# First score stage of a graph network: VectorE operations over two groups of slots, and two mask planes formed on GpSimd

## The edit

In the first layer's score stage groups 0 and 1, and groups 2 and 3, are each taken by one VectorE operation for the hidden values and one for the logits, which needs the PSUM banks as one tensor, and group 6 at an offset in bank 2. The copy of the row sums now stands between the first pair's hidden operation and its logits. VectorE makes the top mask plane only; GpSimd subtracts to make the other two, ahead of its gather. The order of the other operations of VectorE changes as shown.

```diff
--- before.py
+++ after.py
@@ -200,6 +200,8 @@
         yv_at = OHW // 4
         yv = [extra[:, yv_at + k * 512:yv_at + (k + 1) * 512] for k in range(3)]
         assert yv_at + 3 * 512 <= TS
+        yv_pair = extra[:, yv_at:yv_at + 960]
+        yv_one = extra[:, yv_at + 960:yv_at + 960 + 448]
         plb = sb("plb", [P, NPL * C], BF16)
         xg = sb("xg", [P, XT * C])
         ixb = sb("ixb", [P, XT], I32)
@@ -255,7 +257,8 @@
         s_or32 = extra[:, yv_at + 512:yv_at + 512 + XS * P]
         s_m4 = sb("s_m4", [P, XS, NPL + 1])
 
-        banks = [ctx.enter_context(nc.psum_tensor(f"bank{i}", [P, 512], F32)) for i in range(8)]
+        bank_all = ctx.enter_context(nc.psum_tensor("bank", [P, 8 * 512], F32))
+        banks = [bank_all[:, i * 512:(i + 1) * 512] for i in range(8)]
         z_banks, sum_bank = banks[0:7], banks[7]
 
         sorted_d = nc.dram_tensor("sorted_keys", [NF // C, C], F32, kind="Internal").ap()
@@ -419,7 +422,8 @@
 
         def bank_of(g, first):
 
-            return z_banks[SHARES.get(g, g) if first else g]
+            bank = SHARES.get(g, g) if first else g
+            return z_banks[bank][:, C:] if first and bank == 2 else z_banks[bank]
 
         def turn_to(j):
             return sum_bank[:, P:P + 3 * P] if j % 2 else z_banks[NG - 1][:, 0:4 * P]
@@ -723,13 +727,23 @@
                     wait_alone(pool, ix_ready, t + 1)
                 gather(xg[:, k * C:(k + 1) * C], table_d, ixb[:, k:k + 1], xg_in)
 
+            def lower_masks(n):
+                wait_alone(pool, mask_steps, value(pool, n * 3 + 2))
+                nc.gpsimd.tensor_tensor(mk[:, :, 1], mk[:, :, 0], mk_upper[:, :, 0], ALU.subtract).then_inc(mask_steps, 1)
+                wait_alone(pool, mask_steps, value(pool, n * 3 + 3))
+                nc.gpsimd.tensor_tensor(mk[:, :, 2], mk[:, :, 1], mk_upper[:, :, 1], ALU.subtract).then_inc(mk_ready, 1)
+
             def gathers_for_edges(layer, first):
                 def block_of_rows(t, n, R, late):
+                    if first and late:
+                        lower_masks(value(pool, n - 1))
                     for k in range(XT):
                         gather_extra(t, k, q_d)
                     if not late and not first:
                         nc.gpsimd.tensor_tensor(total[:], total[:], x_cur[:], ALU.add).then_inc(total_added, 1)
                 over_rows(pool, layer * (2 * NB), layer * NB, block_of_rows)
+                if first:
+                    lower_masks(NB - 1)
 
             def low_planes(t0, layer):
 
@@ -1735,6 +1749,8 @@
                     ms.wait(dve)
                     v.tensor_scalar(mask_all[:, bass.ds(R * TT, TT)], st_m[:], 0.0, 1.0, ALU.max, ALU.min)
                     ms.done(v.tensor_scalar(mk[:, :, 0], st_m[:], 0.0, 1.0, ALU.max, ALU.min))
+                    if first:
+                        return
                     ms.wait(dve)
                     ms.done(v.tensor_tensor(mk[:, :, 1], mk[:, :, 0], mk_upper[:, :, 0], ALU.subtract))
                     ms.wait(dve)
@@ -1763,6 +1779,37 @@
                     wait_alone(dve, z_used, t * NG + g + 1 + NG)
                     v.tensor_reduce(lg[:, k0:k1], tiles(yv[g % 3][:, 0:(k1 - k0) * C]), AX_X, ALU.add).then_inc(lg_done, 1)
 
+                def hidden_pair(R, g):
+                    n = len(GROUPS[g] + GROUPS[g + 1])
+                    wait_alone(dve, lg_done, R * NG + (g + NG))
+                    wait_alone(dve, z_ps, R * NG + g + 2 + NG)
+                    at = g * 512 + (C if g else 0)
+                    v.scalar_tensor_tensor(tiles(yv_pair[:, 0:n * C]), tiles(bank_all[:, at:at + n * C]), 0.0,
+                                           a2w[:].unsqueeze(1).to_broadcast([P, n, C]), ALU.max, ALU.mult).then_inc(z_used, 2)
+
+                def logits_pair(R, g):
+                    k0, k1 = CUTS[g], CUTS[g + 2]
+                    wait_alone(dve, z_used, R * NG + g + 2 + NG)
+                    v.tensor_reduce(lg[:, k0:k1], tiles(yv_pair[:, 0:(k1 - k0) * C]), AX_X, ALU.add).then_inc(lg_done, 2)
+
+                def hidden_one(R, g, to):
+                    w = len(GROUPS[g]) * C
+                    wait_alone(dve, lg_done, R * NG + (g if to is yv_one else 4) + NG)
+                    wait_alone(dve, z_ps, R * NG + g + 1 + NG)
+                    if g == NG - 1:
+                        wait_alone(dve, xg_in, R * (16 * XT) + 16 * XT)
+                        at = bank_of(g, first)[:, w - XT * C:w]
+                        v.tensor_tensor(at, at, xg[:], ALU.add).then_inc(xg_added, 1)
+                        wait_alone(dve, xg_added, R + 1)
+                    v.scalar_tensor_tensor(tiles(to[:, 0:w]), tiles(bank_of(g, first)[:, 0:w]), 0.0,
+                                           a2w[:].unsqueeze(1).to_broadcast([P, w // C, C]),
+                                           ALU.max, ALU.mult).then_inc(z_used, 1)
+
+                def logits_one(R, g, given):
+                    k0, k1 = CUTS[g], CUTS[g + 1]
+                    wait_alone(dve, z_used, R * NG + g + 1 + NG)
+                    v.tensor_reduce(lg[:, k0:k1], tiles(given[:, 0:(k1 - k0) * C]), AX_X, ALU.add).then_inc(lg_done, 1)
+
                 def make(kind, R, used):
 
                     if used is not None:
@@ -1797,25 +1844,21 @@
 
                     if late:
                         masks(value(dve, R - 1), value(dve, R - 1))
-                    hidden(R, R, 0)
-                    hidden(R, R, 1)
-                    logits(R, 0)
-                    logits(R, 1)
+                    hidden_pair(R, 0)
                     if late:
                         sums(value(dve, R - 1), value(dve, R - 1))
+                    logits_pair(R, 0)
                     next_oct(0)
                     next_oct(1)
-                    hidden(R, R, 2)
-                    hidden(R, R, 3)
-                    logits(R, 2)
+                    hidden_pair(R, 2)
                     next_ort(0)
-                    hidden(R, R, 4)
-                    logits(R, 3)
-                    logits(R, 4)
-                    hidden(R, R, 5)
-                    hidden(R, R, 6)
-                    logits(R, 5)
-                    logits(R, 6)
+                    logits_pair(R, 2)
+                    hidden_one(R, 4, yv_one)
+                    hidden_one(R, 5, yv_pair[:, 0:448])
+                    logits_one(R, 4, yv_one)
+                    logits_one(R, 5, yv_pair[:, 0:448])
+                    hidden_one(R, 6, yv_pair[:, 448:896])
+                    logits_one(R, 6, yv_pair[:, 448:896])
                     next_ort(1)
                     next_oct(2)
 
```

## The program it belongs to

```python
for l in range(3):
    f1 = relu(x[row] @ nb_W[l] + nb_b[l])
    f2 = relu(x[col] @ self_W[l] + self_b[l])
    h = relu(concat([f1, f2], axis=1) @ att1_W[l] + att1_b[l])
    log_alpha = (h @ att2_W[l] + att2_b[l])[:, 0]
    mask = clip(sigmoid(log_alpha) * (ZETA - GAMMA) + GAMMA, 0.0, 1.0)
    rowsum = segment_sum(mask, row, num_segments=n) + 1e-06
    d_inv_sqrt = clip(rowsum ** (-0.5), 0.0, 10.0)
    vals = mask * d_inv_sqrt[row] * d_inv_sqrt[col]
    x = segment_sum(vals[:, None] * x[col], row, num_segments=n)
    out = out + x
```

## Baseline

| what | us |
|---|---|
| time, median of 3 | 9671.87 (9670.36 to 9672.78) |
| the profiled execution's own time | 9671.43 |
| its span in the trace | 9669.7 |
| TensorE busy, whole span | 7864.1 (81%) |
| VectorE busy, whole span | 7867.9 (81%) |
| GpSimd busy, whole span | 3648.1 (38%) |
| 1530 to 3040, within the first score stage: TensorE / VectorE / GpSimd busy of 1510 us | 1435.95 / 1366.75 / 83.26 |
| waits from 1500 to 3100: copy of the sums (line 1745) for TensorE's row sums | 60.5 in 93 waits |
| the same: TensorE's turn (line 1136) for that copy | 33.6 in 92 waits |

### One profiled run, no edit

The page is one execution under the profiler, slowest core; times in us unless marked ns, Lnnn a source line. Parts: engine busy times, 40 slices in busy tenths (PEclk is TensorE's granted clock), DMA queues, the critical chain, the costliest instruction groups (busy, mean ns, idle before and its releaser), DMA issues. The chain is left out here.

```text
span 9669.7 us, 755118 instructions
## 1 busy us (share of the span) xinstructions
PE 7864.1 (81%) x306604; PEld 7522.7 (78%) x306604; DVE 7867.9 (81%) x14007; ACT 3113.8 (32%) x6123; POOL 3648.1 (38%) x4216
## 2 busy tenths in 40 slices
PE   0012239999997999989999799989999799959998
PEld 0012128888886999889899799979998799959998
DVE  9998159999997888877777788877777788878887
ACT  0010026666665444410000344420000244424443
POOL 0001610000000888610000688810000388848885
PEclk9755569998998999999999899999999899979997
DMA  1000127777775666567776566657777566646664
GB/s 29 0 0 10 32 88 241 239 241 240 240 241 186 177 178 178 146 191 209 207 207 203 150 178 178 178 149 207 207 209 206 157 178 178 178 113 178 178 178 111
DMA packets 983306, 1593.40 MB, mean 165 GB/s; under 512 B 249416, under 2 KB 732556, under 8 KB 982832
## 3 DMA queue, kind: packets, MB, share of 16 engines
q1 hardware_dynamic: 954058, 1563.58, 55.3%
q0 software_dynamic: 29152, 28.55, 1.7%
HBM read 1308.68 MB, written 283.01 MB: 165 GB/s over the span
## 5 line engine op out<-in xcount | busy, mean ns | idle before, releaser
L1101 PE MATMUL bank<-tab,extra 128*64 128x64 bf16 x201684 | 3602.2, 197 | 466.9 <-DMA extra<-one_hots 229.4
L1101 PEld LDWEIGHTS bank<-tab,extra 128*64 128x64 fp8e4 x201684 | 3479.6, 113 | 582.0 <-issue 554.6
L752 POOL TENSOR_TENSOR planes<-planes 128x448 f32<-128x448 f32 (+1 forms) x2744 | 2598.4, 950 | 535.7 <-DVE planes L1884 475.2
L943 ACT CAST bank<-planes 128x448 f32<-128x448 bf16 (+1 forms) x2744 | 1471.9, 545 | 1844.1 <-DVE planes L1877 1844.1
L1877 DVE TENSOR_TENSOR planes<-bank,mask_all 128x448 f32<-128x448 f32 (+2 forms) x2744 | 1668.3, 620 | 325.4 <-PE bank L1101 241.9
L1884 DVE TENSOR_TENSOR planes<-planes,bank 128x448 f32<-128x448 f32 (+1 forms) x2744 | 1710.6, 623 | 220.0 <-ACT bank L943 124.9
L1228 PE MATMUL bank<-planes,extra 128*64 128x192 bf16 x39200 | 1839.6, 248 | 14.0 <-POOL planes L752 1.9
L1228 PEld LDWEIGHTS bank<-planes,extra 128*64 128x64 fp8e4 x39200 | 1684.9, 108 | 58.5 <-issue 8.4
L682 POOL DMA_INDIRECT xg<-q_table,ixb x294 | 278.3, 947 | 3757.2 <-ACT ixb L873 2217.4
L1757 DVE SCALAR_TENSOR_TENSOR extra<-bank,a2w 128x448 f32<-128x448 f32 (+1 forms) x2058 | 1264.1, 630 | 446.7 <-PE bank L1124 409.5
L1124 PE MATMUL bank<-plb,extra 128*128 128x64 bf16 x44100 | 1519.1, 195 | 14.0 <-issue 3.1
(11 more groups left out here) (257 smaller groups left out, 4315.6 us busy)
## 6 DMA issues: line engine op xcount, KB each, us to landing
extra<-one_hots SPq DMA_DIRECT2D x1372, 352.0 KB, 3.1
extra<-one_hots SPq DMA_DIRECT2D x2156, 224.0 KB, 2.6
extra<-one_hots SPq DMA_DIRECT2D x588, 208.0 KB
one_hots<-extra SPq DMA_DIRECT2D x490, 224.0 KB, 3.7
one_hots<-extra SPq DMA_DIRECT2D x294, 352.0 KB, 4.2
work<-slot_rows_cols SPq DMA_DIRECT2D x196, 352.0 KB, 4.9
work<-slot_rows_cols SPq DMA_DIRECT2D x294, 224.0 KB, 4.7
work<-slot_rows_cols SPq DMA_DIRECT2D x98, 208.0 KB
```

The lines of the kernel that those rows point to most:

```text
L752: nc.gpsimd.tensor_tensor(tiles(yrl[:, 2, a * C:b * C]), tiles(yrl[:, 1, a * C:b * C]), upper[:, 1, a:b, :], ALU.subtract).then_inc(low_re ...
L943: nc.scalar.copy(tiles(z_banks[g][:, 0:(b - a) * C]), upper[:, 0, a:b, :]).then_inc(high_ps, 1)
L1101: mm = pe.matmul(bank[half * S:(half + 1) * S, i * C:(i + 1) * C], oct_[:, k * P + half * S:k * P + (half + 1) * S], tab[:, at:at + C], st ...
```

## Forecast, written ahead of the run

TensorE was taken to set the pace, VectorE close behind, one loop joining them; +0.7 us after the copy, +0.2 for planes, less 0.4 slack, gave about 0.45 us, times 97 +44 us: 9715 us, range 9650 to 9765.

## Timing with the edit

Slower: a run takes 0.83% more time than it did.

The changed kernel takes 9752.45 us (median of 4, 9748.72 to 9756.47) against 9672.18 us: a ratio of 1.0083 (95% interval 1.0066 to 1.0101), slower by 80 us. The profiled execution took 9748.72 us, its span is 9747.0 us. The trace of the changed kernel has line 1761 for the copy of the row sums, 1163 for the row sums, 1787 and 1793 for the paired hidden and logits operations, 1820 for the one-hots, 732 and 734 for the planes on GpSimd.

What follows compares the result with a forecast made beforehand.

Steps and rivals of the forecast that it cites:

- one loop: First score stage: row sums need the masks, their copy follows, then VectorE's rest of the block ends in the next masks.
- idle time of over 2 us ahead of the copy: VectorE, while the row sums run: it would idle over 2 us there, where it was idle only 0.64 us.
- 1.05 us of logits: First logits, put behind the copy: 1.05 us leave the shadow of the row sums and enter the loop.
- growth of the loop by 0.45 us: First score stage, per block: the loop grows by about 0.45 us once the slack is taken off.
- 44 us forecast: Whole kernel: 97 blocks at 0.45 us each make it 44 us slower.
- +0.7 us: VectorE's way from the copy to the next masks: net growth of 0.7 us a block.
- +0.2 to the planes: Lower mask planes on GpSimd: ready 0.8 us after the top plane instead of 0.6, so +0.2 us.
- -0.4 to slack: Planes ready about 0.4 us before TensorE takes up the row sums; this 0.4 us is subtracted from the growth.
- the gaps ahead of the one-hots: VectorE before the one-hots: the change gains some 0.5 us of small gaps.
- estimate of 0.2 to 0.3: GpSimd: each plane of 50 takes 0.2 to 0.3 us, estimated from 950 ns for 448 elements.
- 0.1 for the fused operations: VectorE in a block: the fused operations save about 0.1 us.
- The way to the other side: Row sums done at 2310.12, copy up to 1 us earlier, TensorE's 0.36 us wait gone: near 9637 us; faster by over 0.2%: 0.17.

## Afterwards

### Why the prediction was right on the direction and the loop, and short in size

**The main cause.** In the first score stage one loop runs through VectorE, the mask planes and TensorE's row sums. The change lengthened it from 17.07 to a mean of 17.91 us a block, about 97 times, and that is the 80 us (9672.18 to 9752.45 us). The lengthening has two parts of about the same size. In the 20 of 77 blocks in which VectorE does not wait ahead of the row one-hots (the one-hots by edge row for the next block, made after the copy in an operation of 1.69 us) a block takes 17.52 us: 0.45 us more than before (where every block held a wait of 0.28 us there), or 44 us in 97 blocks. The other 0.39 us of the mean, 38 us in all, stands in the blocks in which these one-hots wait for TensorE's turns. The worst are the 19 blocks with 4.6 us or more at half clock, of 18.66 us on average.

**Which parts it took.** Three parts of the change were put back alone. With the planes back on VectorE the kernel took 9666.89 us (ratio 1.0001), with groups 2 to 6 in their old single operations and order 9674.46 us (1.0003), with the copy behind the first logits 9714.64 us (1.0048). So the planes on GpSimd and the new second half (with the first groups paired as well) cost 47 us together without the early copy, and the early copy adds 34 us to them. The early copy beside either one of them costs nothing. In the kernel before, the early copy alone (9665.65 us) and the planes on GpSimd alone (9664.12 us) cost nothing either, since idle time elsewhere shrank: with the early copy alone VectorE's idle time between copy and masks fell from 0.70 to 0.10 us, and the start of the row sums to the copy from 2.59 to 2.23 us. The paired operations alone, in the kernel before, were not tried. In blocks without a wait ahead of the row one-hots each part, put back, shortens the loop from 17.52 us: the copy to 16.79 us, the planes to 16.86, the second half to 17.08. The mean block does not follow that order, because with the copy put back VectorE stood idle longer ahead of the row one-hots (0.63 us on average against 0.35).

**Right: the loop as the mechanism, and the direction.** The prediction said that the row sums, their copy, the rest of VectorE's block and the next masks form one loop, that VectorE's saved work would turn into idle time of over 2 us ahead of the copy, and that the kernel would be slower. VectorE is busy 14.80 us of a block instead of 15.44 and waits 2.11 us on average for the copy. It said that 1.05 us of logits leave the shadow of the row sums and enter the loop; between copy and masks VectorE is busy 13.14 us instead of 12.09, which is 1.05 us more. Its growth of the loop by 0.45 us is that of the blocks without a wait for turns.

**Wrong in size: 44 us forecast, 80 measured.** The prediction gave +0.7 us to the way from copy to masks, +0.2 to the planes and -0.4 to slack. In the blocks without a wait for turns copy to masks grew by 0.76 us (12.79 to 13.55), so that term holds there; over all blocks it grew by 1.16 us (to 13.95). What is missing is a term for VectorE waiting longer for TensorE's turns: the prediction let the gaps ahead of the one-hots close and none open, and in the other blocks it came to about 0.4 us of the mean. The planes came to +0.26 us (masks to row sums 1.69 to 1.95; one plane of 50 took 0.28 us, within the estimate of 0.2 to 0.3), and the start of the row sums to the copy shrank by 0.57 us (2.59 to 2.02). So 1.16 + 0.26 - 0.57 = 0.85 us, and 97 x 0.85 = 82 us.

**Luck in two terms.** The +0.7 us does not follow from its own parts, as 1.05 less 0.1 for the fused operations less 0.5 of small gaps is 0.45. The old gaps did close, but new ones came: 0.24 us ahead of group 4's hidden operation, which waits for logits whose buffer it does not need, and 0.1 us ahead of group 6's logits, which follow their own hidden operation at once. With the needless wait taken out the kernel took 9706.84 us (1.0037), 45 us less. The slack of 0.4 us was read from planes that are ready 0.4 us before TensorE takes the row sums up. That lag was no slack: with TensorE standing idle for the planes of VectorE, 1.43 us on average, the row sums still start 1.66 us behind the masks, against 1.69 before. What gave the time back was the stretch behind their start; why it is shorter when TensorE has stood idle was not shown.

**Not foreseen: the clock.** The prediction priced no change of TensorE's clock. In one block of 18.78 us TensorE needed 17.06 us for its work at a granted clock of 0.85, in one of 17.47 us it needed 14.89 us at 0.95, and VectorE's own work was the same; the stretch of 6.83 us at a granted clock of 0.50 began ahead of the long block, so it was not brought on by its length. The Trainium skill, TensorE: Matmul & The Clock Gate (What's actually happening), says that a gate sets the array's clock, full or half, by how busy TensorE has been. The trace agrees in that the granted clock is 0.50 (1.2 of 2.4 GHz) from 2315.64 to 2319.05, behind TensorE's 1.36 us of idle time and the row sums, and 1.00 from 2319.05 to 2329.00. With the needless wait out, the mean wait for the turns halved (0.32 to 0.16 us): a part of its 45 us is this, beside the 0.34 us a block of the shorter list. No run changed the clock and nothing else, so this part of the loss is read from the blocks and not shown by an experiment.

**The way to the other side.** It held that the row sums are really done when the last record of their matmuls ends, 1.4 us behind their start, so that an earlier copy would come up to 1 us earlier and end a wait of TensorE. It fell: in the changed kernel VectorE waits at the copy, and the copy came 2.02 us behind the start of the row sums on average (2313.58 to 2315.61 in the block shown), though the records of the matmuls end sooner. The shortest mean was 1.75 us, with the planes on VectorE.

### What to carry to other kernels

When two engines hand work back and forth once per block, write the loop down with each piece's length and its slack, and judge an operation by whether it lies in the loop, not by how much busy time it saves: here 0.64 us less work of VectorE made each block 0.84 us longer. Go through the whole list to its last consumer, and ask at each step which waits the new order adds. Parts that cost nothing beside one other part can cost together: the planes on GpSimd and the new second half did. Undo parts from the changed kernel as well as adding them to the old one, since only both together show such a sum. And look at the spread of the blocks before explaining their mean: here blocks of 17.5 and of 18.7 us stood side by side, and each kind had its own reason.

### What the runs showed of the hardware

- The blocks of four kernels with quite different idle times averaged 17.07 us (before; planes back on VectorE; early copy alone 17.06; planes on GpSimd alone), and a fifth 17.08. Here is TensorE in the first and in the fifth, the kernel with the old second half:

```profile
1600.00:3000.00 1400.00, 1331.10 (x44629) 1227.37 (x44628) 1266.87 (x2133) 933.24 (x1642) 77.58 (x82) 0.90 0.73 240
```

```profile
1600.00:3000.00 1400.00, 1260.62 (x44605) 1172.69 (x44603) 1200.53 (x1805) 921.98 (x1640) 124.79 (x246) 0.95 0.74 240
```

  TensorE did the same blocks in 70 us less busy time, at a higher clock, and the stage was no shorter. Before the change, and with the planes on GpSimd alone, each of 81 blocks holds 3.41 us at half clock, which begin at the same place, 0.6 and 0.4 us behind the copy. Whether one pace holds all five or the loops happen to agree was not settled.
- Less idle time of TensorE does not mean a higher clock: 0.90 before, with hardly any wait ahead of the row sums; 0.94 and 0.95 in kernels where it waited 1.4 us and 1.3 us there on average (130.2 and 119.1 us in 92 and 91 waits). Where the waits fall within the block seems to matter; the runs don't show the rule.
- A block with more time at half clock was a longer one, in every kernel whose blocks differ much. With the copy put back they averaged 16.79 us with under 2.1 us at half clock (23 blocks) and 18.75 us with over 4.6 (11 blocks); without the needless wait 17.14 (16) and 18.41 (8). With the old second half the blocks took 17.07 and 17.08 us with under and over 2.1 us (39 each): there VectorE never waited for the turns.
- The records of the row sums show a break of about 0.2 us near their end in some blocks (46 matmuls, then 4, in the block shown), with the planes on GpSimd and also with them on VectorE and the copy early (48, then 2). Its reason stays open.
